# The low halves of the first weights move to VectorE, and the third and fourth row groups' transposes move in TensorE's order

### What does this kernel compute?

```python
xn = _layernorm(x, g_norm)
q = xn @ Wq                      # 256 -> 16 heads of 128
kv = xn @ Wkv                    # 256 -> 128 keys, 128 values
k, v = kv[..., :128], kv[..., 128:]
q, k = _l2norm(q * 16.0) * 4.0, _l2norm(k) * 4.0
attn = softmax(einsum('bhid,bjd->bhij', q, k))
out = einsum('bhij,bjd->bhid', attn, v)
```

### What does the change do?

Two subtractions (the low halves of the first pair's query weights and of the key and value weights) go from GpSimd's list to VectorE's, between its row work. VectorE's moments of row groups 2 and 3 come between and ahead of other work of that list, and its low halves of groups 2 and 3 stand elsewhere in it. TensorE transposes row group 2 between the two halves of `kv_project(0)`, and group 3 behind the first query transposes. ScalarE evacuates group 2 ahead of the own keys and values.

```diff
--- before.py
+++ after.py
@@ -310,9 +310,6 @@
 
             for g in range(2):
                 x_rstds(g)
-            wq_split(0)
-            pool.wait_ge(wkv_hi, 1)
-            nc.gpsimd.tensor_tensor(wkv[1][:, :, :], wkv_raw[:, :, :], wkv[0][:, :, :], ALU.subtract).then_inc(wkv_lo, 1)
             for g in range(2, NT // PT):
                 x_rstds(g)
             q_rsqrt(0, 0)
@@ -411,8 +408,8 @@
             act.activation(wkv[0][:, :, :], wkv_raw[:, :, :], ACT.Copy).then_inc(wkv_hi, 1)
             x_evac(1)
             q_evac(0, ps_s[1])
+            x_evac(2)
             kv_evac(0, ps_out)
-            x_evac(2)
             qt_evac(0, 0, ps_s[0][:, 0:OWN])
             x_evac(3)
             wq_split(1)
@@ -611,22 +608,25 @@
                 x_norm(g)
             for g in range(2):
                 x_apply(g)
+            wq_split(0)
             dve.wait_ge(g_loaded, 16)
-            for g in range(2):
-                x_split(g)
-            for g in range(2, NT // PT):
-                x_norm(g)
+            x_split(0)
+            x_norm(2)
+            x_split(1)
+            x_norm(3)
+            dve.wait_ge(wkv_hi, 1)
+            nc.vector.tensor_tensor(wkv[1][:, :, :], wkv_raw[:, :, :], wkv[0][:, :, :], ALU.subtract).then_inc(wkv_lo, 1)
             x_apply(2)
             q_norm_sum(0, 0)
             x_apply(3)
             q_norm_sum(0, 1)
             q_norm(0, 0)
+            x_split(2)
             k_norm_sum(0)
-            x_split(2)
             qt_split(0, 0, ps_s[0][:, 0:OWN])
             q_norm(0, 1)
+            x_split(3)
             k_norm(0, ps_out)
-            x_split(3)
             kt_split(0, ps_s[1][:, 0:OWN])
             v_split(0, ps_out)
             qt_split(0, 1, ps_s[1][:, OWN:W])
@@ -973,10 +973,11 @@
                 x_transpose(g)
                 warm_up(AT_X[g], ps_out[:, 0:OWN], warm)
             q_project(0, ps_s[1])
-            kv_project(0, ps_out, range(HT))
-            for g in range(2, NT // PT):
-                x_transpose(g)
+            kv_project(0, ps_out, range(PT))
+            x_transpose(2)
+            kv_project(0, ps_out, range(PT, HT))
             q_transpose(0, 0, ps_s[0][:, 0:OWN])
+            x_transpose(3)
             kv_project(1, ps_aux, range(PT))
             k_transpose(0, ps_s[1][:, 0:OWN])
             q_transpose(0, 1, ps_s[1][:, OWN:W])
```

### Where does the old version spend its time?

The page is one execution under the profiler, slowest core; times in us unless marked ns, Lnnn a source line. Parts: engine busy times, 40 slices in busy tenths (PEclk is TensorE's granted clock), DMA queues, the critical chain, the costliest instruction groups (busy, mean ns, idle before and its releaser), DMA issues.

```text
span 304.4 us, 4488 instructions; the slowest of 8 cores (302.2 to 304.4 us)
## 1 busy us (share of the span) xinstructions
PE 286.8 (94%) x1677; PEld 247.5 (81%) x1677; DVE 269.6 (89%) x421; ACT 193.6 (64%) x253; POOL 34.9 (11%) x59
## 2 busy tenths in 40 slices
PE   6889999999999999999999999999999998879991
PEld 4778878888888888878887888788879998759891
DVE  4777799979997999799979997999899779979795
ACT  2376968595969596958775767576666744514560
POOL 3562200020002000200020002000200000211122
PEclk9799999999999999999999999999999999999996
DMA  5850200100020002000200010000000000000011
GB/s 145 224 115 2 69 4 1 45 24 2 0 62 9 0 2 70 0 2 0 69 1 2 0 37 1 1 0 2 0 0 2 0 2 0 4 0 0 2 34 34
DMA packets 10021, 7.37 MB, mean 24 GB/s; under 512 B 3856, under 2 KB 9488, under 8 KB 10000
## 3 DMA queue, kind: packets, MB, share of 16 engines
q1 hardware_dynamic: 9728, 7.09, 8.2%
q10 hardware_dynamic: 272, 0.00, 0.1%
HBM read 6.56 MB, written 0.52 MB: 23 GB/s over the span
## 4 chain that ended last, share of the span: by engine, by line
PE 78%; DVE 13%; issue 3%; POOL 2%; ACT 1%; DMA 1%; POOLq 0%; DVEq 0%
PE ps_s L926 26%; PE ps_out L941 26%; PE ps_aux L959 7%; PE ps_aux L900 7%; PE ps_s L1067 3%; PE ps_aux L949 2%; PE ps_aux L907 2%; DVE acc_y L597 1%; PE ps_aux L1078 1%; DVE p_lo L554 1%; DMA x_own<-in_L_attn_x_dram 1%; DVE sum_b L733 1%; PE ps_s L900 1%; POOL rstd L291 1%; PE ps_out L882 1%
## 5 line engine op out<-in xcount | busy, mean ns | idle before, releaser
L397 ACT ACTIVATE p<-ps_s 128x1024 f32<-128x1024 f32 x64 | 65.8, 1029 | 53.1 <-PE ps_s L926 53.0
L554 DVE TENSOR_TENSOR p_lo<-p,p_hi 128x1024 fp32r<-128x1024 f32 x64 | 77.8, 1216 | 12.2 <-ACT p_hi L398 12.2
L398 ACT ACTIVATE p_hi<-ps_s 128x1024 fp32r<-128x1024 f32 x64 | 65.8, 1027 | 0.0
L941 PE MATMUL ps_out<-p_hi,v_lo 128*128 128x512 f32 (+1 forms) x144 | 55.1, 383 | 1.3 <-DVE p_lo L554 1.3
L941 PE MATMUL ps_out<-p_lo,v_hi 128*128 128x512 f32 (+1 forms) x144 | 53.3, 370 | 0.0
L941 PE MATMUL ps_out<-p_hi,v_hi 128*128 128x512 f32 (+1 forms) x144 | 53.1, 369 | 0.0
L926 PE MATMUL ps_s<-qT_lo,kT_hi 128*128 128x512 f32 (+1 forms) x144 | 53.1, 369 | 0.0
L926 PE MATMUL ps_s<-qT_hi,kT_lo 128*128 128x512 f32 (+1 forms) x144 | 53.0, 368 | 0.0
L926 PE MATMUL ps_s<-qT_hi,kT_hi 128*128 128x512 f32 (+1 forms) x144 | 52.9, 367 | 0.0
L565 DVE TENSOR_TENSOR sum_a<-sum_a,p 128x1024 f32<-128x1024 f32 x28 | 34.1, 1219 | 0.0
L941 PEld LDWEIGHTS ps_out<-p_hi,v_lo 128*128 128x128 f32 x144 | 27.2, 189 | 4.9 <-DVE p_lo L554 1.6
(11 more groups left out here) (163 smaller groups left out, 548.5 us busy)
## 6 DMA issues: line engine op xcount, KB each, us to landing
wq_raw<-in_L_attn_Wq_dram SPq DMA_DIRECT2D x8, 256.0 KB, 3.0
wo_raw<-in_L_attn_Wout_dram SPq DMA_DIRECT2D x8, 256.0 KB, 2.7
x_own<-in_L_attn_x_dram SPq DMA_DIRECT2D x2, 256.0 KB, 3.9
x_other<-in_L_attn_x_dram SPq DMA_DIRECT2D x2, 256.0 KB, 3.5
out_dram<-y SPq DMA_DIRECT2D x4, 128.0 KB, 1.7
wkv_raw<-in_L_attn_Wkv_dram SPq DMA_DIRECT2D x1, 256.0 KB, 6.0
wi_gate<-in_L_ffn_w_gate_dram SPq DMA_DIRECT2D x1, 256.0 KB, 5.8
wi_up<-in_L_ffn_w_up_dram SPq DMA_DIRECT2D x1, 256.0 KB, 6.2
```

Source lines behind the costliest of these rows:

```text
L397: act.activation(p32[n % NB][:, :], ps_s[n % 2][:, :], ACT.Exp, scale=SCALE)
L398: act.activation(p_hi[n % NB][:, :], ps_s[n % 2][:, :], ACT.Exp, scale=SCALE).then_inc(p_hi_done, 1)
L554: nc.vector.tensor_tensor(p_lo[n % NB][:, :], p32[n % NB][:, :], p_hi[n % NB][:, :], ALU.subtract).then_inc(p_lo_done, 1)
L941: ins = pe.matmul(ps_out[:, q], v[a][:, t, :], (p_hi, p_lo)[w][n % NB][:, j * (W // per):(j + 1) * (W // per)], start=(t == 0 and m == 0), ...
```

### What were the times without the change?

| | before |
|---|---|
| median of the runs | 307.57 us |
| the profiled execution: its own time | 306.55 us |
| its span on the slowest core (core 4) | 304.4 us |
| spans of the 8 cores | 302.2 to 304.4 us |
| busy, TensorE / VectorE / ScalarE / GpSimd | 286.8 / 269.6 / 193.6 / 34.9 us |

### Faster or slower?

About level: a run takes 0.42% less time than it did.

| | before | after |
|---|---|---|
| median of 18 runs each | 307.22 us | 305.92 us |
| range without runs over 330 us | 305.77 to 310.15 us | 305.25 to 307.00 us |
| profiled execution: its own time | 306.55 us | 305.59 us |
| its spans, 8 cores | 302.2 to 304.4 us | 302.0 to 303.8 us |

The ratio is 0.9958, with a 95% interval of 0.9938 to 0.9979: 0.65 to 1.9 us less, about 1.3 us.

A forecast was written before the change was run, and what follows sets the result against it. The first 30 us bound the change: waits from VectorE's row work through transposes and warm-ups into the first projections. 1.06 us gained less about 0.25 given back makes 0.8: 307.57 becomes 306.8 us, 8 in 10 between 305.6 and 308.2.

The forecast's parts named there:

- first step: Second own row group's normalisation on VectorE: without GpSimd's query-weight subtraction beside it, 1.06 us of interference comes off the path.
- The 1.06 us: Difference between normalising the second own row group (1.79 us) and the first (0.73 us), forecast to come off the path.
- the query projection starts a microsecond earlier: Second transposes and the four warm-up matmuls behind them, taken to be on the chain, start about a microsecond earlier.
- 0.25 us are given back: Group 3's low half now precedes the key norm, so norm and keys' low half come only 0.7 to 0.9 us earlier.
- the rest shifts whole: Behind the low half of the keys VectorE's list is unchanged, so everything later moves by the remaining 0.8 us.
- The strongest way to the other side: Rival: TensorE idles longer ahead of the key transposes, gets the lower clock, pays some 2 us: 308.8 us.

### Why was the prediction right, and which step of it failed?

The forecast was 306.8 us, from 307.57, as a gain of 0.8 us that every core has. The measured time is 305.92 us against 307.22, about 1.3 us less: the direction, the range (305.6 to 308.2 us) and "within 2%" held. The mechanism held in its first step only, and that the number came out is in good part luck: the gain was forecast on the path of every core, where none arrived, and came from two other places.

- "The 1.06 us by which the second normalisation is longer than the first are interference with GpSimd's subtraction." Right, with 0.94 us on a core at full clock: it took 1.68 us beside the subtraction and 0.74 us without. With both subtractions put back on GpSimd in the new order it took 1.68 us again on the four cores where the subtraction ran beside it, and 0.73 to 0.74 us on the four where the subtraction began later. The Trainium skill's page "SBUF — State Buffer" (section "Who interferes with whom") says that `tensor_scalar` on VectorE can run in modes that take a port pair shared with GpSimd, that whoever issues first gets it for the whole instruction, and that the other blocks. The trace agrees on this core: the subtraction ran from 7.50 to 8.77 us, and VectorE's first operation, issued at 7.56 us, took 1.36 us in place of 0.41; the second, at 8.84 us, took 0.40 again. On core 4 the slowed operation is recorded from 7.88 us and the subtraction from 7.92; the profile's times of GpSimd are rough, and don't say which was first.
- "So the query projection starts a microsecond earlier, 0.25 us are given back, and the rest shifts whole." This is the step that failed: the give-back was the whole lead and not a quarter of it. On a core at full clock the query projection came 0.44 us earlier, since it now waited for the first rows' low half. It then took 0.26 us more; the second rows' low half came no earlier than before, as the new list of VectorE has moments of the third row group ahead of it. With 0.44 us of transposes between its halves the key projection ended 0.33 us later, and the low half of the keys, from where on the order is the old one, came 16.14 us behind the first rows on the core compared, against 16.02 us before (15.97 to 16.16 us on seven cores after, 16.02 to 16.40 us on five before). All runs say the same: the cores whose granted clock was 0.994 or more in the mean over their span took 302.59 us before (170 of 432) and 302.74 us after (56 of 144).
- "The strongest way to the other side is a lower granted clock behind a longer pause of TensorE ahead of the key transposes." The pause came (1.6 us on the core compared), and no core's clock fell there. The clock did matter, but on the other side: the rows that I summed were of a core that had it low in the kernel before. Its record shows 0.50 between 10 and 11.5 us, the lower of the two levels (1.2 of 2.4 GHz), and its keys came 17.70 us behind its first rows where cores at full clock had 16.02 to 16.40. In the profiled execution this was so on 3 of 8 cores before and on none after.

What made the kernel faster, by the runs, is that the two subtractions left GpSimd: moved alone they gave 0.9956 of the time before, and the new order alone 1.0011. The gain has two parts. The slowest core's span falls from 304.70 to 304.09 us in the mean though the mean core does not move; spans of single cores over 304.2 us go from 48 of 432 to 4 of 144. (The runs after were made at another time than those before; with the subtractions alone, made side by side, the slowest span is 303.92 against 304.75 us.) And the time of a run outside its slowest span falls from a range of 2.06 to 2.17 us to one of 1.76 to 1.86 us, ranges that don't touch, which is 0.3 us in every run. Together that is 0.9 us in the means, inside the interval of 0.65 to 1.9 us. The kernel's time is that of its slowest core, and the change cut the spread between cores and not the path of a typical one.

Why fewer cores are slow is only partly settled. The clock is what makes them slow: of the 48 spans over 304.2 us before, none belongs to a core with a mean granted clock over 0.992, while 170 of the 432 cores had 0.994 or more. (The mean doesn't tell an early fall from a late one.) In the profiled executions of all nine kernels seven cores' clocks fell between 8 and 13 us, and these cores ended at 304.1 to 306.4 us; of the other 65, two ended over 304.2. In single profiled executions 5 of 24 cores' clocks fell there in the three kernels with the subtractions on GpSimd, and none of 32 in the four with them on VectorE and no delay added.

What brings the fall stays open. TensorE's pause of 0.8 to 1.1 us ahead of the second transposes, which I took for the reason, is not shown to be it. Three matmuls more that fill it left no fall in the profiled execution, but gave 0.9986 with an interval that holds 1. The 0.3 us outside the span could not come with it, and inside the span it may be worth nothing or part of the gain. A pause of 1.13 us behind those transposes in the changed kernel cost nothing (0.9959). Rows made late by VectorE itself gave 0.9984, with one core's clock falling, all cores later by 0.42 us and the spread as small as after the change. The Trainium skill's page "TensorE: Matmul & The Clock Gate" (Part 1) has the same two levels and says that the moment at which the clock rises differs from run to run. The trace agrees between cores of one run: after the change the first four transposes took 1.09 us on one core and 0.63 to 0.72 us on the others. The falls, too, differed between the cores of one run: three fell before and five did not.

### What carries over to other kernels?

On a program of several cores, take the rows of a sum from a core whose clock is full in that stretch. Line cores up by when their first data came, and look at a slow and a fast core of the same execution, before a microsecond is credited to the path. A wait that is shortened early in a tight prologue is easily given back at the next one: follow the gain row by row up to the point where the order is the old one again. Look at the mean of all cores beside the slowest: a change can gain by its spread alone.

### What was not expected of the hardware?

- A run's time outside its slowest span was 2.06 to 2.17 us for each kernel with the first two wide subtractions on GpSimd, and 1.75 to 1.93 us for each without; two small GpSimd instructions more did not bring it back (1.75 to 1.85 us). The profile doesn't show what this time is.
- The clock also falls late in the span, between 264 and 274 us: on 2 of 8 cores before and 4 of 8 after, in the profiled executions. Behind the low half of the keys a core took 280.1 to 280.3 us without this fall and 281.0 to 281.1 us with it. The three that fell early in the kernel before did not fall late; cores that fell late in place of early may be why the mean of all spans stayed (303.18 and 303.19 us) though the early falls, which cost over 1 us each, were gone. Core 7 before, and then after:

```profile
264.00:272.00 8.00, 6.03 (x39) 4.81 (x38) 6.33 (x17) 1.14 (x3) 0.89 (x2) 1.00 0.01 2
```

```profile
264.00:272.00 8.00, 6.17 (x31) 5.16 (x30) 6.32 (x16) 0.68 (x2) 0.89 (x2) 0.81 0.01 2
```
